# Transposing attention's exponentiated scores by DMA instead of on TensorE

### What is the reference?

```python
def attn_b(x, W):                       # x: layer-normed, [B, 2048, 1024]
    kv = x @ W.T
    K, V = kv[..., :d], kv[..., d:]     # d = 1024
    scores = jnp.einsum('bqd,bkd->bqk', x, K) + causal_mask
    attn = jax.nn.softmax(scores, axis=-1)
    return x + jnp.einsum('bqk,bkd->bqd', attn, V)
x = x + mamba(_layernorm(x)); x = x + ffn(_layernorm(x))
x = x + attn_b(_layernorm(x), W); x = x + ffn(_layernorm(x))
```

### What was edited?

ScalarE, right after the exponentials of a tile, waits until the value matmuls that last read the target buffer are done, and issues one transposing DMA from `probs` to `probt` on its own queue. TensorE's transposes and VectorE's copies are gone; the value matmuls wait for the DMA, and the next exponentials into the same buffer wait for it too.

```diff
 # TensorE, query(it)
-            if 1 <= it <= NT:
-                q = it - 1
-                e.wait_ge(a_exp, q + 1)
-                for g in range((q + 8) // 8):
...
-                    last = min(q + 1, g * 8 + 8)
-                    for ci in range(g * 8, last):
-                        i = e.transpose(tb[6 + g][:, (ci - g * 8) * P:(ci - g * 8 + 1) * P],
-                                        probs[q % 2][:, ci * P:(ci + 1) * P], ident[:])
-                    i.then_inc(a_ptr, 1)
             if it >= 2:
                 q = it - 2
-                e.wait_ge(a_ptev, ptg[q + 1])
+                e.wait_ge(d_pt[q % 2], 16 * (q // 2 + 1))
...
             if 9 <= it <= 12:
                 tt = it - 9
                 n = ln_of(1, 0, tt)
                 e.wait_ge(f_xn, n + 1)
-                e.wait_ge(a_ptev, ptg[it])
+                if tt >= 1:
+                    e.wait_ge(f_xnt, n)
 # ScalarE, query(it)
                 e.wait_ge(a_nmax, q + 1)
                 if q >= 2:
-                    e.wait_ge(a_ptr, ptg[q - 1])
+                    e.wait_ge(d_pt[q % 2], 16 * (q // 2))
                 e.activation(probs[q % 2][:, 0:width], ps_s[:, sbase:sbase + width], AF.Exp,
                              bias=nmax[:, q:q + 1], accum_out=rsum[:, q:q + 1]
                              ).then_inc(a_exp, 1)
+                e.wait_ge(a_exp, q + 1)
+                if q >= 2:
+                    e.wait_ge(a_av, q - 1)
+                e.dma_start_transpose(bass.AP(probt[q % 2][:].tensor, probt[q % 2][:].offset,
+                                              [list(probt[q % 2][:].ap[0]), [P, q + 1], [1, P]]),
+                                      probs[q % 2][:, 0:width]).then_inc(d_pt[q % 2], 16)
 # VectorE
                 if 1 <= it <= NT:
                     q = it - 1
-                    for g in range((q + 8) // 8):
-                        cnt = min(q + 1, g * 8 + 8) - g * 8
-                        e.wait_ge(a_ptr, ptg[q] + g + 1)
-                        if g == 0 and q >= 2:
-                            e.wait_ge(a_av, q - 1)
-                        e.tensor_copy(probt[q % 2][:, g * 1024:g * 1024 + cnt * P],
-                                      tb[6 + g][:, 0:cnt * P]).then_inc(a_ptev, 1)
+                    e.wait_ge(a_exp, q + 1)
                     e.reciprocal(recip[:, q:q + 1], rsum[:, q:q + 1])
```

More of the change, by code:

```diff
@@ L208, in build_nc @@
     a_sc, a_nmax, a_exp, a_xpn = S("a_sc"), S("a_nmax"), S("a_exp"), S("a_xpn")
-    a_ptr, a_ptev, a_av, a_x3 = S("a_ptr"), S("a_ptev"), S("a_av"), S("a_x3")
-    ptg = [sum((q + 8) // 8 for q in range(qi)) for qi in range(NT + 1)]
+    a_av, a_x3 = S("a_av"), S("a_x3")
+    d_pt = [S("d_pt0"), S("d_pt1")]
     def sbase_of(q):
```

### Where does the old version spend its time?

How to read it: one execution, slowest core, us unless ns; L and a number is a source line. 1 busy time by engine, 2 the same in 40 slices (tenths; PEclk the granted TensorE clock), 3 DMA queues, 4 the chain that set the end, 5 groups by cost and what they waited for, 6 DMA issues and landing times.

```text
span 1776.5 us, 23667 instructions; the slowest of 8 cores (1754.8 to 1776.5 us)
## 1 busy us (share of the span) xinstructions
PE 1724.0 (97%) x8215; PEld 781.0 (44%) x8380; DVE 684.4 (39%) x1082; ACT 509.8 (29%) x748; POOL 229.6 (13%) x375
## 2 busy tenths in 40 slices
PE   8979989999999899999999999999999999999998
PEld 3433433443444344444444444455444444444443
DVE  2267747757652223123144342364331231231121
ACT  3556637556541112012022011332220120120110
POOL 5545424433210000000010000000000000000000
PEclk9988999999999899999999999999999999999999
DMA  9846665663635521020172231243650201201001
GB/s 168 150 87 119 119 113 108 150 159 52 168 125 173 186 74 48 33 80 31 48 144 82 96 119 59 68 171 129 227 190 25 85 34 48 72 24 66 30 0 60
DMA packets 57299, 174.06 MB, mean 98 GB/s; under 512 B 7488, under 2 KB 7616, under 8 KB 56416
## 3 DMA queue, kind: packets, MB, share of 16 engines
q1 hardware_dynamic: 38592, 111.17, 19.4%
q0 software_dynamic: 10960, 36.05, 13.5%
q10 hardware_dynamic: 7632, 25.32, 3.6%
HBM read 175.00 MB, written 52.43 MB: 128 GB/s over the span
## 4 chain that ended last, share of the span: by engine, by line
PE 87%; DMA 6%; DVE 2%; issue 2%; ACT 1%; DVEq 1%; ACTq 0%; SPq 0%; POOL 0%; POOLq 0%
PE ps_s L581 36%; PE ps L688 19%; PE ps_s L474 5%; PE ps L486 5%; PE ps_s L735 3%; PE ps L551 3%; PE ps L765 3%; PE ps_s L516 3%; DMA xs<-xrm 3%; DMA xin<-x 2%; PE ps L714 2%; PE ps_s L793 2%; PE ps L793 2%; PE ps_s L714 1%; PE ps_s L528 1%
## 5 line engine op out<-in xcount | busy, mean ns | idle before, releaser
L581 PE MATMUL ps_s<-fxnt_b,wgu 128*128 128x512 bf16 x1503 | 331.6, 379 | 1.8
L688 PE MATMUL ps<-wd,h 128*128 128x512 bf16 x1506 | 331.1, 379 | 1.5
L824 ACT ACTIVATE gs<-ps_s 128x512 f32<-128x512 f32 x180 | 107.5, 597 | 737.2 <-PE ps_s L581 722.7
L1076 DVE TENSOR_TENSOR h<-gs,ps_s 128x512 bf16<-128x512 f32 x180 | 123.6, 687 | 424.0 <-ACT gs L824 423.8
L688 PEld LDWEIGHTS ps<-wd,h 128*128 128x128 bf16 x1536 | 150.3, 98 | 181.3
L581 PEld LDWEIGHTS ps_s<-fxnt_b,wgu 128*128 128x128 bf16 x1536 | 150.0, 98 | 179.3
L581 PE MATMUL ps_s<-xnt,wgu 128*128 128x512 bf16 x749 | 170.2, 383 | 8.1 <-DVE h L1076 7.0
L581 PE MATMUL ps_s<-fxnt_a,wgu 128*128 128x512 bf16 x751 | 165.7, 379 | 0.8
L1217 DVE SCALAR_TENSOR_TENSOR xr<-ps,xr 128x512 f32<-128x512 f32 x64 | 41.3, 687 | 278.9 <-PE ps L688 260.9
L486 PE MATMUL ps<-xnt,win 128*128 128x512 bf16 x500 | 127.8, 398 | 1.1 <-issue 0.7
L474 PE MATMUL ps_s<-xnt,win 128*128 128x512 bf16 x498 | 119.6, 380 | 2.5 <-ACT xc L884 0.8
(11 more groups left out here) (144 smaller groups left out, 1510.3 us busy)
## 6 DMA issues: line engine op xcount, KB each, us to landing
xr<-xs SPq DMA_DIRECT2D x64, 512.0 KB, 3.6
wgu<-wgu_c SPq DMA_DIRECT2D x48, 512.0 KB, 7.7
wgu_c<-wgu_i POOLq DMA_DIRECT2D x24, 512.0 KB, 6.4
wd<-wd_c SPq DMA_DIRECT2D x48, 256.0 KB, 6.9
win<-w_in POOLq DMA_DIRECT2D x32, 256.0 KB, 9.7
xrm<-x SPq DMA_DIRECT2D x32, 256.0 KB, 3.7
xs<-xrm SPq DMA_DIRECT2D x32, 256.0 KB, 4.3
xs<-xr ACTq DMA_DIRECT2D x16, 512.0 KB, 2.6
```

The lines of the kernel that those rows point to most:

```text
L581: i = e.matmul(psb[2 * (hi % 2) + gu], wgu[f][hi][:, col:col + P], fxnt[f][c % 2][:, dj * 512:(dj + 1) * 512], start=(dj == 0), stop=(dj = ...
L688: i = e.matmul(psb[4 + 2 * (tt % 2) + half], hsb[f][hi][:, tt * P:(tt + 1) * P], wd[hi][:, half * 512:(half + 1) * 512], start=(hi == 0), ...
L824: e.activation(gsb(f, c, hi)[:], psb[2 * (hi % 2)], AF.Silu, scale=1.0 / 127.0).then_inc(f_silu, 1)
L1076: e.tensor_mul(hsb[f][hi][:], gsb(f, c, hi)[:], psb[2 * (hi % 2) + 1]).then_inc(f_h, 1)
```

### How fast was the old version?

| | us |
|---|---|
| time, median of 3 runs | 1772.86 (1771.98 to 1773.48) |
| the profiled execution: its own time | 1778.08 |
| span of its slowest core (2) | 1776.5 |
| busy in the span: TensorE / VectorE / ScalarE | 1724.0 / 684.4 / 509.8 |
| score matmuls (L735) in 1130 to 1275 us, busy | 60.8 |
| value matmuls (L765) in 1130 to 1275 us, busy | 60.0 |
| transposes (L755), busy | 10.2 |

### What did the forecast say?

TensorE was taken to bound the attention stretch; 7.5 us of transposes less 1.1 and 0.7 left about 5.7 us saved, and 0.7 was allowed for late DMAs: 1772.9 - 5.7 + 0.7 = 1767.9 us, range 1765.5 to 1786.

### Faster or slower?

Run time went up by 1.3%.

The changed kernel takes 1798.11 us in the median (1773.17 us for the kernel before in the same comparison): a ratio of 1.0131, 95% interval 1.0100 to 1.0163. The forecast was 1767.9 us.

A forecast was written before the change was run, and what follows sets the result against it.

The forecast's parts named there:

- Where the change acts: Attention stretch: TensorE, busy nearly throughout, bounds the kernel; the waits run through its score and value matmuls; 136 transposes leave it.
- The saving: TensorE's transposes in the query loop: about 7.5 us removed, less 1.1 and 0.7 us, leaving about 5.7 us.
- Both limits: Last sixteen transposes' 1.07 us becomes wait for VectorE's residual; tiles 6 and 7's 0.39 and 0.45 us hidden behind exponentials.
- The allowance for late DMAs: Added DMA of 32 to 512 KB per tile, wanted 5 to 13 us after issue: 0.7 us allowed for lateness.
- the two tight tiles: Tile 3 (128 KB, about 5 us of room) and tile 15 (about 8 us, during a burst of weight loads).
- The other side: Small-piece transposing DMA at some 40 GB/s: tile 15 takes 13 us, TensorE idles, kernel near 1790 us; chance of slower 0.28.

### Why was the prediction wrong?

**The main cause.** Two of the sixteen transposing DMAs are issued while SyncE's bursts of 512 KB weight loads fill the DMA engines, and their 256-byte pieces advance slowly there. Tile 15's DMA takes 23.3 us and tile 3's 10.9 us, where the others take 2.3 to 6.9, but for tile 4 with 10.1; TensorE waits 15.1 and 6.4 us. With the loads moved out of the way in the changed kernel the time fell from 1797.4 to 1766.3 us, level with the kernel before (1769.1 beside it). With the loads left where they were and a plain copy in rows of up to 4 KB in the transposing DMA's place it was 1768.9 us; with the plain copy cut into 256-byte pieces it was 1792.3.

**Where the change acts: right.** The prediction had TensorE as the bound in the query loop, and its transposes as time of the chain.

**The saving: right in mechanism and in size.** The prediction took 7.5 us of transposes, less 1.1 us that only turn into a wait for VectorE at the end and 0.7 us in which the exponentials are the limit: 5.7 us. Both limits appear: the wait ahead of tile 14's value matmuls grew from 0.9 to 1.8 us, and tiles 8 and 9 waited 1.0 us in sum for the exponentials, up from 0.2. The changed kernel's 26.0 us of losses against a stretch only 20.3 us longer leave 5.7 us saved on the profiled core and 3.9 to 6.0 on five others; with the loads moved, the saving was 1.4 to 5.7 us over the cores, 4.8 in the median. That one core meets the forecast to the tenth is chance.

**The allowance for late DMAs: the step that failed.** The prediction named the two tight tiles, 3 and 15, with about 5 and 8 us of room, and even the burst at tile 15. Then it priced the DMA at twice the 4.1 us that a plain 512 KB store takes in the median, and allowed 0.7 us. The term measured 26.0 us: 21.5 of waits, and 4.5 because the granted clock was at its lower level (1.2 GHz) when the matmuls resumed. Two things were wrong in it.

- It took a median over the whole stretch for two transfers that start in a burst. In the kernel before's own trace the six 512 KB stores issued while such loads ran landed in 6.7 to 9.5 us and the other ten in 2.6 to 4.2, so the price was to be had. Doubling the median, to 8.2 us, came near it by luck. A plain copy of tile 15's bytes in the changed kernel took 10.37 us there and cost TensorE 2.2 us, and one of tile 3's took 7.49 us and cost 3.0. In that run the stretch from the first scores to the last values was as long as in the kernel before (138.5 us against 138.6, medians of the cores): this error alone would have eaten the saving.
- It priced bytes, and the pieces decide: they add the other 20 us (158.8 us for the stretch with the transposing DMA). A plain copy cut into 256-byte pieces, with no transposition in it, took 23.38 us, as the transposing DMA did. Tile 15 has 16 blocks of 128 x 128 and 128 pieces for each, which is 128 on each of 16 DMA engines, where the plain copy in 4 KB rows has 8. While the loads last, each piece goes through with one packet of the loads: from 1268 to 1272 us the loads' queue moved 416 packets and the transposing DMA's 417, so a pair takes 0.15 us on each of the 16 engines. The plain copy went one for one as well (222 packets of the loads and 213 of ScalarE's queue in 4 us of its burst), but each of its packets carries 4 KB. On the whole, tile 15's 120 added pieces on each engine cost 23.3 - 10.4 = 12.9 us, about 0.11 us each; the last of them ran without loads beside them, and 345 went through in the 1 us from 1277 us on. For tile 3, with 32 pieces on each engine against 8 rows of 1 KB, 3.4 us for 24 pieces is 0.14 us each.

The Trainium skill ("DMA: Bandwidth & Descriptors", section "Queues, rings and completion order") says that each DMA engine takes its queues in turn, a packet at a time. The one-for-one counts, 416 to 417 here, agree with such turns.

**The other side: right in direction, near in time, half right in cause.** It was a transposing DMA that moves small pieces and for that runs at some 40 GB/s, with tile 15 at 13 us and 1790 us in all. The small pieces are there, but the rate hangs on the loads beside them: tile 15's 512 KB in 23.3 us are about 22 GB/s. Outside the bursts it runs well: tile 14's 480 KB landed in 4.2 us, over 110 GB/s, and the twelve of the sixteen that landed in 4.3 us or less cost TensorE nothing. The Trainium skill ("Advanced Engine Details and Errata", section "X-Bar Transpose (TRN2)") puts transposing DMAs on a level with regular ones. Outside the bursts the trace comes close to that (4.2 us against 2.9 for the plain copy of tile 14); in the second burst it was 23.3 against 10.4, so there the measurement decides.

### What carries over to other kernels?

Price a new DMA by the transfers that were issued at the same moment, not by a median over the stretch, and by its pieces as well as its bytes: ask what other queue will be full when it is issued, and how many packets it puts on each DMA engine beside that queue's. When a transfer moves onto the path of the bottleneck engine, look first at the last tile and the first ones, which have the least room, and at the bursts of prefetches that begin there because buffers come free. Prefetches with slack can yield: delaying them cost the kernel before nothing, and it took the whole loss of the changed kernel away. The delay moved with the loads, to two tiles that had more room.

### What did the runs show of the hardware that was not expected?

- Issuing a transposing DMA holds ScalarE's queue longer than a plain one: 1.20 to 2.83 us (1.35 in the median) against 0.47 us for the plain copy and 0.60 for the plain copy in 256-byte pieces (medians); in the run with the loads moved, up to 7.03 us while they ran.
- Behind a small-piece DMA in a burst the queue itself backs up: the plain store that follows tile 15's DMA took 12.57 us to issue, and 12.65 us behind the plain copy in pieces, where 0.33 to 0.6 us is usual. Such stores were not on the chain here.
- In the second burst the first packet of tile 15's DMA came about 4.5 us after the issue, whether it was the transposing DMA, the plain copy or the plain copy in pieces. For tile 14, outside the bursts, it came about 1.1 us after the issue.
- The wait for tile 15 cost TensorE more than its length: the granted clock was 0.50 for the first 4.5 us after it, which added 2.8 us to 32 matmuls.
